# Query copies by DMA, product groups that end with their slot, and an opening in slices

### Which function is being tuned?

```python
xn = layernorm(x)                                   # last axis
# attention: 16 heads of 64, by a plain reshape of (b*s, 1024) to (H, b, s, 64)
Q, K, V = [(xn @ W.T).reshape(16, b, s, 64) for W in (Wq, Wk, Wv)]
att = softmax(Q @ K.T, axis=-1)
y = (att @ V).reshape(b, s, -1) + xn
a = (y - mean(y, (1, 2))) / sqrt(var(y, (1, 2)) + 1e-5)
# experts: gates are a softmax over the best 2 of 8 logits, 0 elsewhere; no activation between
f = sum(gates[:, e:e+1] * ((xn @ w_in[e].T) @ w_out[e].T) for e in range(8))
out = x + a + f
```

### Which lines change?

Four things are changed. In blocks 1 to 15 VectorE writes each query tile once, half of it into each row half, and two DMAs per block copy it to the other half. The plan of the product matmuls is made over all 1024 slots at once, gives none to the first 22 slots, and cuts a slot's share where a group of 32 is complete, so that the next group begins in the next slot. The weights of the projections are loaded in column slices; ahead of the first slot only 2 Q, 4 K and 2 V items of block 0 are projected, over six banks, and the rest goes into slots of block 0. The w_out loads are spread in four parts between loads of w_in, and the second block's x is loaded behind the first slice of Wv.

```diff
@@ -50,9 +50,19 @@
 NU = 2 * NE
 NG = 8 * NU
 
+PRO_QK = (0, 1, 8, 9, 10, 11)
+PRO_V = (0, 2)
+X0 = {0: (("qk", 12),), 1: (("qk", 13), ("v", 1)), 2: (("qk", 14), ("v", 3)),
+      3: (("qk", 15),), 4: (("qk", 2),), 5: (("qk", 3),), 6: (("qk", 4),),
+      33: (("qk", 5),), 34: (("qk", 6),), 35: (("qk", 7),), 36: (("gl", 0),)}
+M_FIRST = 22
+
 
 def slot_cost(b, c):
     cost = 0.0
+    if b == 0:
+        for what, i in X0.get(c, ()):
+            cost += {"qk": 4.0, "v": 8.0, "gl": 2.0}[what]
     if c % 8 == S_OTR:
...
@@ -69,14 +79,28 @@
 
 def mm_plan():
 
-    out = []
-    for b in range(NB):
-        room = [max(0.0, 5.7 - slot_cost(b, c)) for c in range(SLOTS)]
-        total, acc = sum(room), 0.0
-        for c in range(SLOTS):
-            out.append(256 * b + int(round(256 * acc / total)))
-            acc += room[c]
-    out.append(256 * NB)
+
+
+
+    cost = [slot_cost(i // SLOTS, i % SLOTS) for i in range(NB * SLOTS)]
+    for c in range(M_FIRST):
+        cost[c] = 1000.0
+    lo, hi = 0.0, 40.0
+    for _ in range(60):
+        lev = (lo + hi) / 2
+        if sum(max(0.0, lev - k) for k in cost) < 32 * NG:
+            lo = lev
+        else:
+            hi = lev
+    out, want, at = [], 0.0, 0
+    for k in cost:
+        out.append(at)
+        want += max(0.0, hi - k)
+        to = max(at, min(32 * NG, int(round(want))))
+        if to // 32 > at // 32:
+            to = (at // 32 + 1) * 32
+        at = to
+    out.append(32 * NG)
     return out
 
...
@@ -205,16 +227,15 @@
         return self.sb["ARF"][:, o:o + 1024]
 
 
-    def load_wout(self, g, u):
+    def load_wout(self, g, u, h):
         e, jc = u // 2, u % 2
-        if u >= 2:
+        if u >= 2 and h == 0:
             g.wait_ge(self.S["f0_full"], 8 * (u - 1))
         src = self.dram["wout"][e, jc]
-        o = R_WOUT + (u % 2) * 16384
-        for h in range(4):
-            g.dma_start(out=self.AR[:, o + h * 4096:o + (h + 1) * 4096],
-                        in_=src[:, h * 4096:(h + 1) * 4096]
-                        ).then_inc(self.S["wout%d" % (u % 2)], 16)
+        o = R_WOUT + (u % 2) * 16384 + h * 4096
+        g.dma_start(out=self.AR[:, o:o + 4096],
+                    in_=src[:, h * 4096:(h + 1) * 4096]
+                    ).then_inc(self.S["wout%d" % (u % 2)], 16)
 
     def load_win(self, g, r):
...
@@ -225,6 +246,13 @@
         g.dma_start(out=self.AR[:, o:o + 2048],
                     in_=self.dram["win"][e, ic][:, h * 2048:(h + 1) * 2048]
                     ).then_inc(self.S["win%d" % (r % 4)], 16)
+
+    def load_w(self, g, w, m, c0, n, sem):
+        src = self.dram[w].rearrange("(kt p) n -> p kt n", p=128)
+        o = R_W + m * 8192
+        dst = self.AR[:, o:o + 8192].rearrange("p (kt n) -> p kt n", kt=8)
+        g.dma_start(out=dst[:, :, c0:c0 + n], in_=src[:, :, c0:c0 + n]
+                    ).then_inc(self.S[sem], 16)
 
     def gpsimd(self, g):
...
@@ -236,23 +264,21 @@
         g.memset(sb["small"][:], EPS).then_inc(S["init"], 1)
         g.dma_start(out=sb["ident"][:], in_=dram["idin"]
                     ).then_inc(S["ident"], 16)
-        for m, w in enumerate(("wq", "wk", "wv")):
-            src = dram[w + "T"].rearrange("(kt p) n -> p kt n", p=128)
-            o = R_W + m * 8192
-            dst = AR[:, o:o + 8192].rearrange("p (kt n) -> p kt n", kt=8)
-            for hv in range(2):
-                g.dma_start(out=dst[:, hv * 4:(hv + 1) * 4, :],
-                            in_=src[:, hv * 4:(hv + 1) * 4, :]
-                            ).then_inc(S[w], 16)
-            if m == 0:
-                g.dma_start(
-                    out=sb["wg"][:].rearrange("p (kt n) -> p kt n", kt=8),
-                    in_=dram["wgT"].rearrange("(kt p) n -> p kt n", p=128)
-                    ).then_inc(S["wg"], 16)
-        self.load_wout(g, 0)
+        self.load_w(g, "wqT", 0, 0, 256, "wqa")
+        self.load_w(g, "wkT", 1, 0, 512, "wka")
+        self.load_w(g, "wvT", 2, 0, 512, "wva")
+        self.load_w(g, "wkT", 1, 512, 512, "wkb")
+        self.load_w(g, "wvT", 2, 512, 512, "wvb")
+        self.load_w(g, "wqT", 0, 256, 768, "wqb")
+        g.dma_start(
+            out=sb["wg"][:].rearrange("p (kt n) -> p kt n", kt=8),
+            in_=dram["wgT"].rearrange("(kt p) n -> p kt n", p=128)
+            ).then_inc(S["wg"], 16)
+        for h in range(4):
+            self.load_wout(g, 0, h)
         for r in range(2 * NG):
-            if r % 16 == 4 and r // 16 + 1 < NU:
-                self.load_wout(g, r // 16 + 1)
+            if r % 16 in (4, 6, 8, 10) and r // 16 + 1 < NU:
+                self.load_wout(g, r // 16 + 1, (r % 16 - 4) // 2)
             self.load_win(g, r)
 
...
@@ -270,6 +296,18 @@
         o = R_XT + (b % 2) * 2048
         sy.dma_start(out=self.dram["xtd"][b], in_=self.AR[:, o:o + 2048]
                      ).then_inc(self.S["xts%d" % (b % 2)], 16)
+
+    def copy_q(self, sy, b):
+
+        S = self.S
+        sy.wait_ge(S["f1_free"], F1["qk", b, 7] + 1)
+        o = R_QT + (b % 2) * 4096
+        lo = self.AR[0:64, o:o + 4096].rearrange("p (s n) -> p s n", s=8)
+        hi = self.AR[64:128, o:o + 4096].rearrange("p (s n) -> p s n", s=8)
+        sy.dma_start(out=hi[:, :, 0:256], in_=lo[:, :, 0:256]
+                     ).then_inc(S["qdup"], 16)
+        sy.dma_start(out=lo[:, :, 256:512], in_=hi[:, :, 256:512]
+                     ).then_inc(S["qdup"], 16)
 
     def spill_y(self, sy, b):
...
@@ -331,6 +370,8 @@
                     self.load_x(sy, b + 2)
                 if c == S_LNTR[1] + 1 and b + 1 < NBO:
                     self.spill_xt(sy, b + 1)
+                if c == S_QK[7] + 1 and b + 1 < NB:
+                    self.copy_q(sy, b + 1)
                 if b == NB - 1 and c == 40:
                     sy.wait_ge(S["f1_full"], F1["v", NB - 1, 3] + 1)
...
@@ -409,6 +450,45 @@
         if i >= 1:
             pe.wait_ge(self.S["f1_free"], i)
 
+    def pe_pro(self, pe):
+        S, xt = self.S, self.xt(0)
+        last = None
+        for th in range(2):
+            pe.wait_ge(S["xn"], th + 1)
+            for kt in range(8):
+                last = pe.transpose(
+                    self.s0b[:, th * 1024 + kt * 128:
+                             th * 1024 + (kt + 1) * 128],
+                    self.xn(0, th)[:, kt * 128:(kt + 1) * 128],
+                    self.sb["ident"][:])
+            last.then_inc(S["pro_full"], 1)
+        pe.wait_ge(S["xt"], 2)
+        n = 2
+        for i in PRO_QK:
+            pe.wait_ge(S["wqa" if i < 8 else "wka"], 16)
+            if n >= 6:
+                pe.wait_ge(S["pro_free"], n - 5)
+            bank = self.BK[PRO_BANK[n % 6]]
+            for kt in range(8):
+                last = pe.matmul(bank[:, 0:256],
+                                 self.wslice(i // 8, kt, (i % 8) * 128, 128),
+                                 xt[:, kt, :], start=(kt == 0),
+                                 stop=(kt == 7))
+            last.then_inc(S["pro_full"], 1)
+            n += 1
+        pe.wait_ge(S["wva"], 16)
+        for i in PRO_V:
+            pe.wait_ge(S["pro_free"], n - 5)
+            bank = self.BK[PRO_BANK[n % 6]]
+            for kt in range(8):
+                last = pe.matmul(bank[:, 0:512],
+                                 xt[:, kt, (i // 2) * 128:(i // 2 + 1) * 128],
+                                 self.wslice(2, kt, (i % 2) * 512, 512),
+                                 start=(kt == 0), stop=(kt == 7))
+            last.then_inc(S["pro_full"], 1)
+            n += 1
+        pe.wait_ge(S["pro_free"], N_PRO)
+
     def pe_lntr(self, pe, b, th):
         S = self.S
...
@@ -534,9 +616,29 @@
                              start=(s == 0), stop=(s == 14))
         last.then_inc(S["av"], 2)
 
+    def wait_block0(self, pe, n, scores):
+
+        S, q, m = self.S, n // 16, (n % 16) // 2
+        if scores and q == 0 and m >= 4:
+            pe.wait_ge(S["f1_free"], F1["qk", 0, 8 + m] + 1)
+        if scores and n % 16 == 0 and 2 <= q < 8:
+            pe.wait_ge(S["f1_free"], F1["qk", 0, q] + 1)
+        if not scores and n == 8:
+            pe.wait_ge(S["f1_free"], F1["v", 0, 3] + 1)
+
     def pe_slot(self, pe, b, c):
         if c % 8 == S_OTR and 8 * b + c // 8 >= 1:
             self.pe_otr(pe, 8 * b + c // 8 - 1)
+        if b == 0:
+            for what, i in X0.get(c, ()):
+                if what == "qk":
+                    pe.wait_ge(self.S["wqb" if i < 8 else "wkb"], 16)
+                    self.pe_qk(pe, 0, i)
+                elif what == "v":
+                    pe.wait_ge(self.S["wvb"], 16)
+                    self.pe_v(pe, 0, i)
+                else:
+                    self.pe_gl(pe, 0)
         if b + 1 < NB:
             if c in S_LNTR:
...
                 self.pe_lntr(pe, b + 1, S_LNTR.index(c))
@@ -553,33 +655,25 @@
         S, sb = self.S, self.sb
         pe.wait_ge(S["init"], 1)
         pe.wait_ge(S["ident"], 16)
-        self.pe_lntr(pe, 0, 0)
-        self.pe_lntr(pe, 0, 1)
```

(115 more changed lines are left out.)

### What does the profiler show before the change?

The page is one execution under the profiler, slowest core; times in us unless marked ns, Lnnn a source line. Parts: engine busy times, 40 slices in busy tenths (PEclk is TensorE's granted clock), DMA queues, the critical chain, the costliest instruction groups (busy, mean ns, idle before and its releaser), DMA issues.

```text
span 3435.0 us, 69844 instructions; the slowest of 8 cores (3401.3 to 3435.0 us)
## 1 busy us (share of the span) xinstructions
PE 3221.0 (94%) x26498; PEld 1211.4 (35%) x26498; DVE 1059.0 (31%) x2278; ACT 2013.1 (59%) x2100; POOL 178.1 (5%) x338
## 2 busy tenths in 40 slices
PE   4999999999999999999999999999999999999999
PEld 2333333333333333333333333333333333344444
DVE  2313223232314131313232232323231412255544
ACT  0566666766666666766676767676666668600000
POOL 1000000000000000000000000000000000000000
PEclk9899999999999999999999999999999999999999
DMA  9537262544435262626262625353444433511212
GB/s 173 101 44 128 44 116 59 96 85 73 99 70 116 56 130 47 133 43 129 44 124 43 120 51 100 64 91 83 77 83 75 87 70 69 170 65 62 71 59 98
DMA packets 93516, 296.05 MB, mean 86 GB/s; under 512 B 10256, under 2 KB 26640, under 8 KB 85008
## 3 DMA queue, kind: packets, MB, share of 16 engines
q0 software_dynamic: 50432, 207.69, 35.6%
q1 hardware_dynamic: 42768, 83.90, 7.3%
HBM read 465.67 MB, written 33.55 MB: 145 GB/s over the span
## 4 chain that ended last, share of the span: by engine, by line
PE 82%; DVE 10%; DMA 4%; issue 3%; DVEq 1%; ACT 0%; POOL 0%; SPq 0%; ACTq 0%; POOLq 0%
PE P_F L491 24%; PE P_O L521 13%; PE P_S L505 13%; PE P_S L610 10%; PE P_F L446 8%; PE P_O L532 5%; PE P_F L457 3%; DMA yd<-AR 3%; PE P_F L610 3%; DVE AR L720 2%; DVE AR L656 2%; DVE AR L657 1%; DVE AR L654 1%; DVE AR L655 1%; PE P_F L469 1%
## 5 line engine op out<-in xcount | busy, mean ns | idle before, releaser
L389 ACT ACTIVATE AR<-P_S 128x1024 bf16<-128x1024 f32 x2048 | 1984.3, 1021 | 972.0 <-PE P_S L507 970.3
L491 PE MATMUL P_F<-AR 128*128 128x512 bf16 x4096 | 1067.0, 382 | 100.4 <-DVE AR L720 100.2
L521 PE MATMUL P_O<-AR 128*32 128x512 bf16 x8192 | 636.7, 388 | 0.0
L505 PE MATMUL P_S<-AR 64*128 64x512 bf16 x2048 | 630.4, 385 | 3.9 <-ACT AR L389 3.7
L507 PE MATMUL P_S<-AR 64*128 64x512 bf16 x2048 | 631.4, 385 | 0.0
L491 PEld LDWEIGHTS P_F<-AR 128*128 128x128 bf16 x4096 | 341.5, 97 | 628.3 <-issue 376.0
L532 PE MATMUL P_O<-AR,onesb 128*32 128x512 bf16 x4096 | 402.1, 382 | 0.0
L610 PE MATMUL P_S<-AR 128*128 128x512 bf16 x1640 | 362.4, 379 | 1.3 <-DVE AR L720 1.3
L446 PE MATMUL P_F<-AR 128*128 128x256 bf16 x2048 | 282.9, 284 | 53.7 <-DVE AR L657 48.4
L682 DVE CAST AR<-P_O 128x512 bf16<-128x512 f32 x128 | 88.5, 692 | 700.5 <-PE P_O L532 700.1
L505 PEld LDWEIGHTS P_S<-AR 64*128 64x128 bf16 x2048 | 139.9, 94 | 455.1 <-issue 447.9
(11 more groups left out here) (70 smaller groups left out, 1185.3 us busy)
## 6 DMA issues: line engine op xcount, KB each, us to landing
AR<-win POOLq DMA_DIRECT2D x256, 512.0 KB, 7.9
AR<-wout POOLq DMA_DIRECT2D x64, 1024.0 KB, 27.1
AR<-xb SPq DMA_DIRECT2D x48, 512.0 KB, 15.5
md<-AR SPq DMA_DIRECT2D x128, 128.0 KB, 7.3
AR<-md SPq DMA_DIRECT2D x8, 2048.0 KB, 10.7
out<-AR SPq DMA_DIRECT2D x16, 512.0 KB, 2.6
xtd<-AR SPq DMA_DIRECT2D x8, 512.0 KB, 24.1
yd<-AR SPq DMA_DIRECT2D x16, 256.0 KB, 16.4
```

The source lines that it names most:

```text
L389: ac.activation(AR[:, o:o + 1024], self.pS[n % 2][:, 0:1024], AF.Exp, bias=-EXPS).then_inc(S["exp"], 1)
L491: mm = pe.matmul(self.BK["F0"][:, 0:512], self.AR[:, a:a + 128], self.AR[:, w:w + 512], start=(kt == 0), stop=(kt == 31))
L505: pe.matmul(self.pS[n % 2][:, 0:512], AR[0:64, k0:k0 + 128], AR[0:64, q0:q0 + 512], start=True, stop=True)
L521: pe.matmul(self.pO[j * 32:(j + 1) * 32, 0:512], vb[:, 2 * m + j // 2, th, (j % 2) * 32:(j % 2 + 1) * 32], AR[:, o + (j // 2) * 512:o + (j ...
```

### What were the times without the change?

| | before |
|---|---|
| time, median of 3 runs (lowest to highest) | 3570.79 us (3422.11 to 3897.38) |
| time of the profiled execution | 3437.25 us |
| its span, slowest core (all cores) | 3435.0 us (3401.3 to 3435.0) |
| TensorE matmul busy | 3221.0 us, 94% of the span |
| VectorE busy | 1059.0 us, 31% |
| ScalarE busy | 2013.1 us, 59% |
| granted TensorE clock, mean of that core | 0.988 |
| the chain that ended last | TensorE 82%, VectorE 10%, DMA 4%, issue 3% |

### What happened to the run time?

The edit saved 5.1% of the run time.

The changed kernel takes 3251.59 us (median of 4 runs, 3243.56 to 3664.5) against 3496.86 us for the kernel before beside it (3422.11 to 3897.38). The ratio is 0.9493, with a 95% interval of 0.9431 to 0.9554: it is faster by 5.1%. Executions in which one die ran at a lower granted clock are left out of every ratio, here and in the experiments; of those that count, two took 3243.56 and 3243.99 us, and the profiled one 3259.18 us.

The account below looks back on a forecast made before the run. The prediction took TensorE, busy for 94% of the span, as the bound. It summed 95 + 35 + 30 - 15 = 145 us off 3437 us profiled, or 3422 us unprofiled: about 3280 us, range 3240 to 3370 us.

Parts of the forecast that it names:

- TensorE is the bound, so its waits come off the end: Long stage: TensorE's removed waits shorten the span while slots, about 2.8 us, stay above ScalarE's about 2 us.
- The eviction of the product bank: 128 product groups reopening one bank: TensorE's 100.2 us wait for VectorE's cast gets covered by next-slot work, 95 us gone.
- What comes back from short slots: Slots cut at a group's end and empty slots in the first 22 fall to ScalarE's pace, 15 us back.
- The query copies: Projections and transposes waiting on VectorE: two copies instead of four save about 35 us over 15 blocks; DMAs cost nothing.
- The opening: Before the first slot: slices and six banks bring scores 50 us earlier, less about 20 us of moved projections, 30 us.
- The way to the other side: Attention slots: denser TensorE work lowers clock to 0.93, 195 us back, ending near 3475 us; slower by over 2%: 0.02.

### Why was the prediction right in direction and size, and where its terms were off?

The main cause of the measured gain is the cut: the next product group no longer opens in the middle of a slot, behind the eviction of the one PSUM bank. Put alone on the kernel before it gives 69 us of the 3422.9 us (ratio 0.9797), and taken alone out of the changed kernel it costs 98 to 106 us (3349.4 us). The wait itself goes from 100.2 to 0.5 us. In steps, the whole gain of 174 us (by the ratio) to 179 us (by the shortest times) is: the cut 69 us, the copies by DMA 48 us more, the spread w_out loads 18 to 20 us more, and the rest, which is the opening and its plan over all slots, 36 to 44 us. The shares hang on the order of the steps: taken out of the changed kernel one at a time, the cut is worth about 100 us, the copies about 49 us and the spread loads about 80 us.

- **TensorE is the bound, so its waits come off the end.** Right. Its idle time fell by 153 us and its busy time by 24 us; together they are the 177 us of span. ScalarE's pace was touched mostly in slots that the cut left with one to three product matmuls.
- **The eviction of the product bank, forecast at 95 us.** Right as a mechanism: in the timeline after, the 0.69 us cast lies beneath the next slot's scores and value products. The forecast read the wait as 0.8 us at each of 128 groups. In the trace it is 1.11 us in 90 cases, and by the plan 46 of the 128 groups already began with a slot; the total of 100.2 us is the same. The Trainium skill, "PSUM — Partial Sum Buffer", PSUM bank collisions raise a hardware error, has the rule that makes this wait needed: engines are to be kept apart by bank with semaphores, since the hardware does not arbitrate. The trace agrees as far as it goes: the last matmuls of a group end at 404.36 us, the cast runs from 404.53 to 405.22 us, and the next group opens in the same bank at 405.74 us. With one bank only other work can fill that time; a second bank for the groups was not tried.
- **What comes back from short slots, forecast at 15 us with the empty slots.** Too small. With the cut alone on the kernel before, waits for ScalarE rose from 3.7 to 36.0 us; in the changed kernel they are 26.2 us. A slot cut to one product matmul lasts 1.72 us, less than two exponentials (1.94 us), and the long slot after it can't give that time back. Net, 95 - 15 was to be 80 us for the cut, and it was 69 us on the old plan. On the new plan it is worth about 100 us, and the waits account for most of both. On the old plan the cut takes away 97 us of waits for the cast and brings 32 us for ScalarE, 65 us net. On the new plan, on core 1 with the cut taken out, 97 groups open inside a slot instead of 82 and wait 124.1 us; the cut takes these away and brings 22 us for ScalarE (5.4 to 27.2 us), 101 us net.
- **The query copies, forecast at 35 us.** Too small: 48 us, and 45 to 53 us when undone alone. The prediction worked it out from the projections' wait for the fourth copy, scaled to 15 blocks, and named the transposes' wait but added nothing for it. Put back alone, the two waits are 40.6 and 6.8 us. The two DMAs per block (4.1 us to landing) are waited for nowhere.
- **The opening, forecast at 30 us with first scores at 38 us.** Right in kind, a little small: scores begin at 30.3 us, and the opening together with the plan over all slots is worth 36 to 44 us. No run separates the two; about 10 us of it are fewer waits for ScalarE (37.8 us on core 1 with the old opening and plan and all else as changed, 27.2 us in the changed kernel), which belong to the plan. The first eleven projections of the kernel before took 1.8 to 1.9 us each: 2048 columns in 1.87 us are 1.1 per ns, near the lower of TensorE's two clock levels (1.2 GHz), though the granted clock of that stretch was 1.00. The five after them took 1.2 us. In the changed kernel only four take 1.75 to 1.89 us. The busy time of all projections fell by 7 us (282.9 to 275.8, of which 8.1 us lie ahead of the first slot), which the sum had left out.
- **The w_out loads in slices, not priced at all.** This step failed: the sum named these loads nowhere and so put them at nothing. With the cut and the copies on the old opening, spreading them gives 18 us. There the spill of y is issued 6.6 us behind each burst; it lands in 16.7 us behind 4 MB and in 8.8 us with the loads spread, and VectorE's 39.8 us of waits for it and TensorE's 15.6 us behind them go. In the changed kernel the same spreading does something else: with the burst put back, the spill still lands in 2.3 us, but TensorE waits 66.1 us for w_in, and the ratio to the kernel before is 0.9726 instead of 0.9493, 80 us. By the new plan the w_in loads behind a burst have 6 slots to land where they had 12, which is the likely reason; no run changed the spacing alone. The Trainium skill, "DMA: Bandwidth & Descriptors", Issuing engines are not separate DMA queues, says that transfers of all issuing engines run on the same 16 DMA engines and interleave. The traces agree where a burst and a spill meet: the spill is issued by SyncE and the burst ahead of it by GpSimd, and the spill's landing moves from 8.8 us (loads spread) to 16.7 us (burst), all else the same.
- **The way to the other side, a lower granted clock under denser work.** It did not occur in the long stage, where it was feared: TensorE is busy for 1981.4 of the 2000 us from 400 to 2400 us, and the granted clock there is 1.00. In the opening it did. On core 0 of the changed kernel TensorE was busy for 7.6 of the 9 us from 21 to 30 us at a granted clock of 1.00; then the clock was 0.66 from 30 to 50 us and 0.89 from 50 to 80 us, where the kernel before has 1.00 throughout on that core. By the busy times there (13.0 and 24.4 us) this costs at most about 7 us, an estimate, and likely less, since until 45.3 us TensorE waited for Wv in any case. On core 7 it stayed near 0.8 until 160 us, as on core 7 of the kernel before from 80 us on.

The forecast of 3280 us lies 28 to 36 us above the measured time. In the order of the steps above, the cut, net of what comes back, was sized 11 us too large, the copies 13 us and the opening 6 to 14 us too small, and the 18 to 20 us of the spread loads were missing. That the sum came within 36 us is in part luck, since the first error has the other sign.

### What carries over to other kernels?

Where one PSUM bank takes one accumulation group after another, let a group end where other TensorE work follows that is at least as long as the eviction; look at what the cut does to the slot's length against the next-slowest engine. Spread a large prefetch over the small loads it shares the DMA engines with, and check it again when the order of its consumers changes: a burst that cost 18 us with one spacing of the groups cost 80 us with another, through another wait. Price every line of a diff that moves a transfer, not only those that move compute.

### What did the runs show of the hardware that was not expected?

The same 4 MB burst hit the cores of one chip very differently. In the kernel with the burst put back, the fastest core waited 12.8 us for w_in and spanned 3257.8 us, the slowest 66.1 us and 3326.6 us, while the changed kernel's cores stay within 22 us and none waits for w_in. Why some cores get less of the transfer rate was not tried.

Each stall at the bank cost TensorE slightly more than its length. With only the cut taken out, the 4096 product matmuls of core 1 are busy for 1059.4 us instead of 1042.8 us, at a granted clock of 0.998 and 0.999. The mean of one matmul is 380 ns in both, so none takes longer; the 97 breaks cost 0.17 us each because matmuls that follow one another without a break overlap in the profile, and across a break they do not.
